# Order of the filler work and of the value products in a top-k attention stream

### What does this kernel compute?

```python
def _topk_cross_attn(h, ctx, w_q, b_q, w_kv, b_kv, w_co, b_co):
    q = (h @ w_q + b_q).reshape(B, L, H, D)
    kv = (ctx @ w_kv + b_kv).reshape(B, Lc, 2, H, D)
    k, v = (kv[:, :, 0], kv[:, :, 1])
    scores = jnp.einsum('bqhd,bkhd->bhqk', q, k) / jnp.sqrt(jnp.float32(D)).astype(h.dtype)
    top_s, top_i = jax.lax.top_k(scores, TOPK)          # TOPK = 16
    attn = jax.nn.softmax(top_s, axis=-1)
    v_bh = jnp.transpose(v, (0, 2, 1, 3))
    vg = jnp.take_along_axis(v_bh[:, :, None, :, :], top_i[..., None], axis=3)
    o = jnp.einsum('bhqk,bhqkd->bqhd', attn, vg).reshape(B, L, C)
    return o @ w_co + b_co

h = _ln(x) * (1 + sc_mca) + sh_mca
x = x + _topk_cross_attn(h, context, w_q, b_q, w_kv, b_kv, w_co, b_co) * g_mca
h = _ln(x) * (1 + sc_mlp) + sh_mlp
x = x + _swiglu(h, w_m1, b_m1, w_m2, b_m2) * g_mlp
```

### What was edited?

Keys and values of batch p + 1 are computed at tiles 0 to 7 of batch p, ahead of all else. Output projection, norm and first feed-forward matmuls of batch p - 1 begin six tiles earlier. Norm and queries of batch p + 1 move from the end of the batch before and tiles 0 to 5 to tiles 43 to 50, behind the up-projections. The products are issued for one head (tile) at a time, five tiles behind, with one head's four matmuls in a row. The waits follow the new order of the X banks, and the lead-in is four tiles shorter.

```diff
--- before.py
+++ after.py
@@ -86,6 +86,7 @@
 TOP = 4
 TILES = NT * H
 LEAD = 2
+SINGLE = B * TILES
 
 
 
@@ -421,15 +422,15 @@
 
         def query_ln(b):
 
-            return [1, 2, 3, 5][b]
+            return [1, 2, 4, 6][b]
 
         def ffn_ln(b):
 
-            return [4, 6, 7, 8][b]
+            return [3, 5, 7, 8][b]
 
         def up_at(n):
 
-            return 27 + (2 * n + 1) * 3 // 4
+            return 21 + (2 * n + 1) * 3 // 4
 
         def copy_probs(eng, L, b, att, j):
 
@@ -616,17 +617,17 @@
                     step.wait()
                     pool.tensor_tensor(hid[:, j, :], ups[j % 2], e, ALU.mult).then_inc(hid_ready.handle, 1)
 
-                for i in range(-TILES - 4, (B + 1) * TILES):
+                for i in range(-TILES, (B + 1) * TILES):
                     p, c = i // TILES, i % TILES
-                    if c == 22 and p >= 1:
+                    if c == 16 and p >= 1:
                         rstd_at(L, ffn_ln(p - 1))
-                    if c == 60 and 0 <= p + 2 < B:
-                        rstd_at(L, query_ln(p + 2))
+                    if c == 43 and p + 1 < B:
+                        rstd_at(L, query_ln(p + 1))
                     if 0 <= p < B:
                         difference(i)
-                    if c == 12 and 0 <= p + 1 < B:
+                    if c == 6 and p + 1 < B:
                         context_values(p + 1, 0)
-                    if c == 14 and 0 <= p + 1 < B:
+                    if c == 8 and p + 1 < B:
                         context_values(p + 1, 1)
                     for j in range(NH):
                         if c == up_at(2 * j + 1) + 1 and p >= 1:
@@ -967,24 +968,24 @@
 
                 def filler(p, c):
                     if p >= 1:
-                        if c == 16:
+                        if c == 10:
                             attended(p - 1)
-                        if c == 26:
+                        if c == 20:
                             ln_out(ffn_ln(p - 1), p - 1, 2)
                         for n in range(2 * NH):
                             if c == up_at(n):
                                 up_out(p - 1, n)
-                    if 0 <= p + 1 < B:
-                        if c == 1:
+                    if p + 1 < B:
+                        if c in (1, 3):
+                            keys(p + 1, c // 2)
+                        if c in (5, 7):
+                            values(p + 1, c // 2 - 2)
+                        if c == 46:
                             ln_out(query_ln(p + 1), p + 1, 1)
-                        if c in (3, 5):
-                            queries(p + 1, c // 2 - 1)
-                        if c in (7, 9):
-                            keys(p + 1, c // 2 - 3)
-                        if c in (11, 13):
-                            values(p + 1, c // 2 - 5)
-
-                for i in range(-TILES - 4, (B + 1) * TILES):
+                        if c in (48, 50):
+                            queries(p + 1, c // 2 - 24)
+
+                for i in range(-TILES, (B + 1) * TILES):
                     p, c = i // TILES, i % TILES
                     if 0 <= i < B * TILES:
                         exponentials(i)
@@ -1515,6 +1516,11 @@
                         x = pe.transpose(T[0][:, k * P:(k + 1) * P], pn[:, j % 3, k * P:(k + 1) * P], ident[:, :])
                     x.then_inc(pT_psum.handle, 1)
 
+                def product(p, g, t, r, k):
+                    m = NT * g + t
+                    return mm(O[rows(r), t * P:(t + 1) * P], vzs[p % 2][:, k, head(G * (g % 4) + r), :], hT[:, (G * m + r) % 8, k * P:(k + 1) * P],
+                              start=k == 0, stop=k == NT - 1)
+
                 def products(m):
                     p, g, t = m // 16, m // NT, m % NT
                     pe.wait_ge(pT_act.handle, pT_act.before(L, G * m + G))
@@ -1524,9 +1530,20 @@
                         pe.wait_ge(v_ready.handle, v_ready.before(L, 2 * p + 2))
                     for k in range(NT):
                         for r in range(G):
-                            x = mm(O[rows(r), t * P:(t + 1) * P], vzs[p % 2][:, k, head(G * (g % 4) + r), :], hT[:, (G * m + r) % 8, k * P:(k + 1) * P],
-                                   start=k == 0, stop=k == NT - 1)
+                            x = product(p, g, t, r, k)
                     x.then_inc(pv_done.handle, 1)
+
+                def one_product(j):
+                    p, g, t, r = j // TILES, j // 16, j % 16 // G, j % G
+                    pe.wait_ge(pT_act.handle, pT_act.before(L, j + 1))
+                    if j % 16 == 0 and g:
+                        pe.wait_ge(ou_ready.handle, ou_ready.before(L, g))
+                    if j % TILES == 0:
+                        pe.wait_ge(v_ready.handle, v_ready.before(L, 2 * p + 2))
+                    for k in range(NT):
+                        x = product(p, g, t, r, k)
+                    if r == G - 1:
+                        x.then_inc(pv_done.handle, 1)
 
                 def tokens(g):
                     pe.wait_ge(ou_ready.handle, ou_ready.before(L, g + 1))
@@ -1558,9 +1575,11 @@
                     project("q2", m, k, xnT, q_psum)
 
                 def keys(b, m, k):
-                    if k == 0:
-                        pe.wait_ge(q_ready.handle, q_ready.before(L, 4 * b + 2 * m + 2))
                     if m == 0 and k == 0:
+                        if b >= 3:
+                            pe.wait_ge(ffn_read.handle, ffn_read.at(L, b - 3, NT))
+                        elif b:
+                            pe.wait_ge(q_ready.handle, q_ready.before(L, 4 * b))
                         pe.wait_ge(cx_loaded.handle, cx_loaded.at(L, b, 1))
                     project("k2", m, k, cxT, k_psum)
 
@@ -1614,6 +1633,8 @@
                 def down(f, t, part):
                     if part == 0:
                         if t == 0:
+                            if f + 2 < B:
+                                pe.wait_ge(q_ready.handle, q_ready.before(L, 4 * f + 12))
                             pe.wait_ge(hid_ready.handle, hid_ready.at(L, f, NH))
                         if t >= 2:
                             pe.wait_ge(ffn_read.handle, ffn_read.at(L, f, t - 1))
@@ -1623,43 +1644,47 @@
                         x.then_inc(ffn_psum.handle, 1)
 
                 def filler(p, c):
-                    if 0 <= p + 1 < B:
-                        if c == 0:
-                            if p >= 2:
-                                pe.wait_ge(ffn_read.handle, ffn_read.at(L, p - 2, NT))
-                            elif p >= 0:
-                                pe.wait_ge(v_out.handle, v_out.before(L, 2 * p + 2))
-                            ln_turn(query_ln(p + 1))
-                        if 2 <= c < 6:
-                            queries(p + 1, (c - 2) // 2, c % 2)
-                        if 6 <= c < 10:
-                            keys(p + 1, (c - 6) // 2, c % 2)
-                        if 10 <= c < 14:
-                            values(p + 1, c - 10)
+                    if p + 1 < B:
+                        if c < 4:
+                            keys(p + 1, c // 2, c % 2)
+                        if 4 <= c < 8:
+                            values(p + 1, c - 4)
                     if p >= 1:
-                        if c == 15:
+                        if c == 9:
                             attended(p - 1)
-                        if 17 <= c < 21:
-                            project_out(p - 1, c - 17)
-                        if c == 25:
+                        if 11 <= c < 15:
+                            project_out(p - 1, c - 11)
+                        if c == 19:
                             pe.wait_ge(out_read.handle, out_read.before(L, 2 * p))
                             ln_turn(ffn_ln(p - 1))
                         for h in range(4 * NH):
-                            if c == 27 + h * 3 // 4:
+                            if c == 21 + h * 3 // 4:
                                 up(p - 1, h // 2, h % 2)
                         if 52 <= c < 60:
                             down(p - 1, (c - 52) // 2, c % 2)
+                    if p + 1 < B:
+                        if c == 45:
+                            if p >= 1:
+                                pe.wait_ge(sil_ready.handle, sil_ready.at(L, p - 1, NH))
+                                pe.wait_ge(up_raw.handle, up_raw.at(L, p - 1, NH))
+                            else:
+                                pe.wait_ge(v_out.handle, v_out.before(L, 2 * p + 4))
+                            ln_turn(query_ln(p + 1))
+                        if 47 <= c < 51:
+                            queries(p + 1, (c - 47) // 2, 1 - c % 2)
 
                 ln_read(3, B - 1, 1)
                 pe.wait_ge(w_rest.handle, w_rest.before(3, 1))
                 pe.wait_ge(vz2_ready.handle, vz2_ready.before(3, 2))
-                for i in range(-TILES - 4, (B + 1) * TILES):
+                for i in range(-TILES, (B + 1) * TILES):
```

(34 more changed lines are left out.)

### What did one profiled run look like?

One profiled execution on the slowest core, in us unless ns is written; L12 is line 12 of the kernel. 1 busy time (PEld: TensorE's weight loads), 2 busy tenths in 40 slices (PEclk: granted clock), 3 DMA queues, 4 the chain that ended last, 5 costly groups with the idle time before them and its releaser, 6 DMA issues.

```text
span 3846.4 us, 44953 instructions
## 1 busy us (share of the span) xinstructions
PE 3421.2 (89%) x16432; PEld 1750.3 (46%) x16432; DVE 2031.8 (53%) x4482; ACT 1584.8 (41%) x2671; POOL 616.9 (16%) x550
## 2 busy tenths in 40 slices
PE   7899898998899998999988998788789999999996
PEld 4333444333555555444344334466564444444444
DVE  3555454562121222466544664144447899898982
ACT  1444444443211121344544444122225567566562
POOL 1000000000000000000000000000003346455464
PEclk8999999998899998899999999787777589888798
DMA  2000000000100001000000000200000000000000
GB/s 91 6 6 1 1 1 6 1 1 30 76 1 5 5 8 72 0 6 6 1 1 1 6 1 1 101 1 0 0 0 12 1 6 1 6 1 6 1 1 11
DMA packets 11417, 46.55 MB, mean 12 GB/s; under 512 B 1376, under 2 KB 5728, under 8 KB 9568
## 3 DMA queue, kind: packets, MB, share of 16 engines
q1 hardware_dynamic: 10656, 42.00, 3.0%
q0 software_dynamic: 576, 2.10, 0.2%
HBM read 42.00 MB, written 2.10 MB: 11 GB/s over the span
## 4 chain that ended last, share of the span: by engine, by line
PE 70%; DVE 11%; ACT 8%; POOL 5%; issue 5%; DMA 1%; another core or an unknown queue 0%; DVEq 0%; SPq 0%; POOLq 0%; ACTq 0%
PE S L1179 13%; PE O L1193 6%; PE A L1697 5%; PE S L1508 4%; ACT pT L739 3%; PE A L1156 3%; PE T L1707 3%; PE S L1431 2%; PE S L1156 2%; PE T L1515 2%; PE T L1290 2%; PE T L1234 2%; DVE tmp L2086 2%; PE T L1280 2%; DVE tmp L2104 2%
## 5 line engine op out<-in xcount | busy, mean ns | idle before, releaser
L739 ACT ACTIVATE pT<-S 128x512 f32<-128x512 f32 x1024 | 558.1, 596 | 921.7 <-PE S L1179 920.6
L1898 DVE TENSOR_REDUCE negmax<-S 128x1 f32<-128x512 f32 x512 | 353.3, 690 | 720.1 <-PE A L1156 569.4
L598 POOL TENSOR_TENSOR pn<-probs 128x512 f32<-128x512 f32 x256 | 325.0, 1273 | 411.1 <-ACT probs L917 404.8
L1179 PE MATMUL S<-W 32*128 32x512 f32 x1024 | 347.2, 659 | 48.9 <-ACT pT L739 47.4
L1179 PE MATMUL S<-stk 32*128 32x512 f32 x1024 | 345.6, 645 | 46.5 <-ACT pT L739 44.8
L1898 DVE TENSOR_REDUCE negmax<-A 128x1 f32<-128x512 f32 x512 | 348.2, 680 | 0.0
L1156 PE MATMUL S<-stk 32*128 32x512 f32 x512 | 306.0, 679 | 12.7 <-DVE negmax L1898 5.5
L1156 PE MATMUL A<-stk 32*128 32x512 f32 x512 | 306.0, 679 | 0.0
L1156 PE MATMUL S<-W 32*128 32x512 f32 x512 | 293.0, 652 | 5.3 <-issue 4.1
L1156 PE MATMUL A<-W 32*128 32x512 f32 x512 | 293.8, 654 | 0.0
L1515 PEld LDWEIGHTS T<-ident,pn 128*128 128x128 f32 x1024 | 128.5, 162 | 247.9 <-issue 170.5
(11 more groups left out here) (355 smaller groups left out, 5985.1 us busy)
## 6 DMA issues: line engine op xcount, KB each, us to landing
W<-in_w SPq DMA_DIRECT2D x4, 2048.0 KB, 12.9
cx<-in_ctxT SPq DMA_DIRECT2D x12, 512.0 KB, 3.7
W<-in_w SPq DMA_DIRECT2D x1, 4358.0 KB, 14.4
W<-in_w SPq DMA_DIRECT2D x1, 3328.0 KB, 16.5
stk<-in_pw SPq DMA_DIRECT2D x2, 1536.0 KB, 6.6
W<-in_w SPq DMA_DIRECT2D x1, 3072.0 KB, 15.0
stk<-in_pw SPq DMA_DIRECT2D x1, 2304.0 KB, 9.0
x_all<-in_x SPq DMA_DIRECT2D x4, 512.0 KB, 14.7
```

Source lines behind the costliest of these rows:

```text
L598: pool.tensor_tensor(pn[:, i % 3, :], probs[:, i % 2, :], probs2[:, i % 2, :], ALU.subtract).then_inc(pn_ready.handle, 1)
L739: act.activation(hT[:, i % 8, :], S[i % 2][:, :], ACT.Exp, scale=QSC).then_inc(exp_ready.handle, 1)
L1179: mm(S[i % 2][:, :], k[rows(r), g, t * P:(t + 1) * P], q[rows(r), g, :], start=True, stop=True).then_inc(second_psum.handle, 1)
L1898: dve.tensor_reduce(negmax[:, gg % 2, t, row:row + 1], F[i % 2][:, :], AX.X, ALU.max, negate=True).then_inc(max_ready.handle, 1)
```

### How long did it take before?

| | |
|---|---|
| median of 3 runs | 3856.05 us (3853.57 to 3873.57) |
| profiled execution | 3848.22 us, span 3846.4 us |
| TensorE busy | 3421.2 us, 89% |
| VectorE busy | 2031.8 us, 53% |
| ScalarE busy | 1584.8 us, 41% |
| GpSimd busy | 616.9 us, 16% |
| first and last scores of the stream | 2902.6 and 3752.2 us |

### Did it help?

New time over old: 1.0161, so slower.

The changed kernel takes 3916.76 us (3916.12 to 3924.85), against 3858.02 us for the kernel before, measured beside it: a ratio of 1.0161, interval 1.0143 to 1.0179; the medians lie 58.7 us apart. The two profiled executions lie 67.9 us apart by their spans (3914.3 and 3846.4 us), since the one of before is a quick one of its kind; what follows divides these 67.9 us.

The account below looks back on a forecast made before the run. VectorE's selection (about 2.7 us a tile) and, where feed-forward work is threaded in, TensorE were taken to set the top-k stream's pace. +62, +10, -27 and -8 gave net +37: 3893 us, 8 times in 10 between 3855 and 3945.

Parts of the forecast that it names:

- Slower, by the products: Top-k stream: a lone head's product costs about 1.0 instead of 0.25 us; chance of slower by over 0.5%, 0.74.
- Sixty-two us in the feed-forward stretches: 96 tiles with feed-forward matmuls in three passes lose 0.65 us each, after what little idle time there is: +62 us.
- 10 us more for the stretches with projections: Top-k stream, stretches where projections are threaded between the tiles: a loss of 10 us.
- Plain stretches return to full clock: Some 45 half-clock tiles without filler work, about 3.5 us each, return to about 2.9 as TensorE works more: -27 us.
- Eight us saved at the start: First batch no longer has keys, values and the second batch's norm between its own norm and first tile: -8 us.
- Moving the norms and queries otherwise changes nothing: Top-k stream: apart from the saving at the start, the new places of norms and queries cost or save nothing.
- The strongest way to the other side: Full clock is worth more, products overlap transposes and scores, the stream follows VectorE throughout: about 3810 us; faster by over 0.5%, 0.14.

### Why was the prediction right, and which steps missed?

In what follows a tile is one head and 128 queries, a plain stretch one in which no filler matmuls (projections, feed-forward) stand between the tiles, and the clock the share of 2.4 GHz that TensorE was granted (1.00 is its upper level of 2.4 GHz, 0.50 its lower of 1.2 GHz, a value between them a mean over both).

**Slower, by the products: right.** The forecast was 3893 us, within 3855 to 3945, slower with a chance of 0.74; the kernel went from 3858.02 to 3916.76 us. The main cause is the issue of the value products one head at a time. Put alone into the old order, single products made it 3925.65 us, a ratio of 1.0167, against 1.0161 for the whole change. A head has a 32-column output. With four heads interleaved, neighbouring matmuls write different column groups, and four heads take 1.08 us; alone, between transposes and scores, one head takes 1.06 us. The forecast took this price from the windowed attention of the same trace, where a single head took 1.06 us, and it held. The Trainium skill, TensorEngine Tiling (Array Packing), section Key Properties, says that "Different tiles can execute LdWeights and Matmul in parallel"; by that rule the interleave is worth having, and the trace agrees, as the 32 records of four heads took 1.08 us interleaved and 2.46 us head after head. The same section says that a change of the tiling mode drains the engine. A lone head between transposes and scores costs 1.06 us, more than the 0.61 us of a head in a row of four, which would fit that; no run here separates it from the lost overlap of one head with the next.

**Sixty-two us in the feed-forward stretches: nearly right.** The step was 0.65 us a tile in 96 tiles, and 10 us more for the stretches with projections. In a feed-forward stretch at full clock a tile went from 3.17 to 3.90 us, 0.73 more, with TensorE never idle. Batches two to four together became 86.0 us longer, where the forecast had 62 + 10 = 72; the 86.0 also hold what the clock gave back there and VectorE's new waits, told below. The 10 us were too few: with single products in the old order, the first 16 tiles of the second batch, which hold the projections to queries, keys and values, took 63.0 instead of 48.4 us, 14.6 more in that batch alone. The changed kernel has its projections at other tiles, so what they cost there is not separated.

**Plain stretches return to full clock: right, and the size is known in part.** The step was that plain stretches, where the clock stood at half, rise to full clock and give 27 us back. The first batch has no feed-forward work; it went from 200.9 us at a mean clock of 0.64 to 183.2 us at 0.94, 17.7 us less, with VectorE busy 172.07 of 183.20 us. That the products do this, and not the order, is shown by the new order with single products in the first batch only: that batch took 183.1 us at 0.94, against 206.2 us at 0.62 with interleaved groups in the same order. Exchanging the loops in the groups, which made four heads take 2.46 us, gave 184.8 us at 0.82. The fourth batch gained too: with single products in the old order, its first 16 tiles, next to all plain, took 42.7 us at 1.00 instead of 54.0 us at 0.60, 11.3 less. In that kernel the first batch was 15.9 us shorter (185.0), so these two stretches gave 27.2 us, near the 27 of the forecast. In the changed kernel itself the first eight tiles of the fourth batch, plain in both kernels, took 21.1 us at 1.00 instead of 25.0 at 0.72; beyond that, what the clock gave in its later batches is not separated from their losses. The Trainium skill, TensorE: Matmul & The Clock Gate, section What's actually happening, says that "the default state is throttled, and activity releases the throttle". That more matmul time brought the clock up agrees. But the kernel before stood at 0.50 from 3000 to 3020 us with TensorE busy 20.00 of 20 us in the records, and the changed kernel at 1.00 in the same window, busy 20.00 of 20 us as well. So the busy share of the profile did not tell which level was granted, and here the measurement decides.

**Eight us saved at the start: wrong.** The forecast thought that keys and values out of the way would bring the first scores earlier. They came at 2906.1 instead of 2902.6 us. The stages ahead, which the change leaves alone, ended 1.6 us earlier in this execution (the last value product of the windowed attention starts at 2861.2 against 2862.8 us), so the lead-in proper took 44.9 instead of 39.8 us, 5.1 more; the other five kernels with the new order took 43.6 to 45.0 us for it, the other one with the old order 40.4. The chain of waits of the changed kernel before the first tile:

```profile
2890.05 1.27 POOL vz L606
...
2891.77 1.27 POOL vz L606
...
2893.13 0.29 POOL rstd L543
...
2893.44 1.04 POOL rstd L545
...
2894.51 0.42 DVE xn L2159
...
2897.05 0.82 DVE xnT L2165
...
2897.97 3.75 PE T L1568 x4
2901.72 2.89 PE A L1568 x4
...
2904.64 1.46 ACT stk L942 x2
...
2906.14 1.18 PE S L1509 x6
```

GpSimd adds the value bias of the first batch before the root of the norm that leads to the first queries, so the norm now stands behind the values (this root comes at 2893.44 us, in the kernel before at 2884.82, ahead of the adds). The work was reordered, not taken off the chain.

**"Moving the norms and queries otherwise changes nothing": wrong.** The new order with interleaved groups took 3887.33 us, 28 us above the kernel before run beside it (3859.36 us). Part of it is a wait of VectorE at tile 44 of the second and third batch, 7.0 us at the longest and 13.9 in both, for the reciprocal root of a norm that GpSimd reaches only after an earlier tile's difference and the three operations of a gated feed-forward product. With the norm's statistics and root three tiles earlier the same kernel took 3868.66 us, ratio 1.0036 instead of 1.0071. Its second and third batch then took 212.9 and 215.4 us, no longer than before the change (214.2 and 217.3). The 14.9 us that are left between the two profiled executions lie elsewhere: 3.2 us in the untouched stages ahead, 5.1 in the lead-in, 7.2 in the first batch (208.1 us at a clock of 0.61 instead of 200.9 at 0.64), and all other stretches together are 0.6 us shorter. Why the first batch is longer stays open; one execution's batch can scatter by as much, as two kernels with the same program from the second batch on took 216.2 and 224.2 us for the fourth. With single products the order costs nothing in sum: 3916.76 us in the new one, 3925.65 in the old one, with ratios of 1.0161 and 1.0167, although VectorE's waits for the root add up to 17.7 us there. Moving the statistics gave 8.4 us there, so about half of the wait was hidden: during the 8.9 us in which VectorE stood in the second batch TensorE was busy throughout, where with interleaved groups it was busy 5.77 of 7.0 us. So the two halves of the change do not add: 28 for the order alone and 66 for the products alone made 59 together, by the medians.

**The strongest way to the other side**, products that overlap with transposes and scores, did not come: with single products, scores start at 3209.57, transposes at 3210.62 and the product at 3211.21 us, each when the one before it ends by its duration of about 1.1 and 0.6 us. The first batch alone came near to following VectorE (busy 172.07 of 183.20 us); in the second VectorE was busy 197.25 of 257.00 us.

In sum, the terms were +62 +10 -27 -8 = +37, and the profiled executions gave 86.0 - 17.7 + 3.5 - 3.9 = 67.9; the medians 58.7. The gap of 30.9 us is 14.0 in batches two to four (86.0 against 72), 9.3 by which the first batch stayed below the 27 for the clock, and 11.5 at the start, less 3.9 in the tail, for which the forecast had no term. As part of the clock's gain is inside the 86.0, the losses in these batches were underrated by more than 14.0 us: the projections, the waits of the new order and 0.73 instead of 0.65 us a tile. How they share it is not separated.

### What carries over to other kernels?

Matmuls with few output columns can owe their price to neighbours that go to other column groups, as here (1.08 us for four heads interleaved, 1.06 for one alone): look for the same shape issued alone elsewhere in the trace before splitting such a group, and multiply the difference by the tiles where TensorE sets the pace. Where another engine sets it and the clock has fallen, the costlier form can be faster, and one kernel can want both, as single products in the first batch alone took 3864.36 us against 3887.33 us with groups throughout, both in the new order. That is no faster than the kernel before (ratio 1.0009); single products in the first batch of the old order were not tried. When a step with a helper on another engine is moved, find what that engine's program has ahead of the helper at the new place: a reciprocal root of 1.3 us on GpSimd stopped VectorE for 7 to 9 us.

### What was not expected of the hardware?

Exchanging two loops, which more than doubled the products' time (1.08 to 2.46 us for four heads), left the kernel's time unchanged (ratios 1.0071 and 1.0068): the first batch gained 21.4 us by the clock, and the second and third lost 18.6 and 7.1 us (228.7 to 235.8). And four heads one after the other take 2.46 us, 0.61 a head, where a head alone takes 1.06: a head costs less behind another head than between transposes and scores, even without the interleave. Four such heads had been expected at about 4 us; no run separates overlap between them from what the change to other shapes costs.
